# Roots by a power on GpSimd and one Newton round, and VectorE's order laid anew, in an audio tower on eight cores

## The chip, the cores and the metric

The kernel runs on the 8 cores of one Trainium2 chip; each core computes 8 of the 64 sequences, as 4 pairs, with no exchange between cores. The metric is the device time of the slowest core in microseconds; the time of a kernel is the median of its runs.

## The reference

Input x is 64 x 375 x 64. Two blocks follow, each with a residual branch:

```python
h = tok(x)                      # tanh layers, then a 15-tap convolution with stride 2: 64 x 188 x 64
h = h + attn0(layernorm(h))     # 32 heads of 2, rms-normed queries and keys, causal
h = h + moe(layernorm(h))       # 16 experts, 2 chosen; inside, its result is layer-normed with gamma and beta
h = h + attn1(layernorm(h))     # 8 heads of 8, layer-normed queries and keys, softmax over the top 30% (56 of 188)
h = h + ffn(layernorm(h))       # only the 93 highest-routed of 188 rows
```

Each layer norm, each rms norm and each head norm needs 1 / sqrt(variance + eps). Per pair of sequences these are the roots `a` (before attn0), `b` (queries and keys of attn0, 94 x 256 values), `c` (before the experts), `d` (inside them), `f` (before attn1), `g` (heads of attn1, 94 x 64 values) and `r` (before the last block). `a`, `c`, `d`, `f` and `r` are 94 x 4 values.

## The kernel before

Each engine has one instruction stream, written by hand; streams meet through semaphores. `Steps` and `Stages` turn the name of a step and a pair's number into the semaphore value to wait for. Even within VectorE a step that reads what the step ahead wrote waits for its semaphore.

The four pairs are pipelined. In its own period i the kernel runs, of pair i, the middle of attn0, the gate, the 16 experts, `mixed` and `norm_heads`; of pair i + 1 the scores of attn0; of pair i + 2 the token layers, `norm_tok` (root `a`), `roots0` and `scaled0` (root `b`); of pair i - 1 the scores of attn1 and the selection of its top values; of pair i - 2 the rest of attn1 and `back_norm` (root `r`). In period 0 there is no selection yet. After period 3 a drain and a tail finish what is left.

**The selection** (`first_max`, L1949, and `topk`, L1958) is by far VectorE's largest work: per pair 8 chunks of 3 tiles of 128 x 188, each in 7 rounds of MAX8 (L1968) and MATCH_REPLACE8 (L1973), the first MAX8 at L1953. They are 39 instructions a chunk and 312 a pair, of which VectorE may do any number between two steps of other work. `topk` is a generator; `fill(n)` (L2000) takes the next n instructions from it. `DVE_ORDER` and `DVE_BESIDE` (L196, L200) give the order of stages in a period, `FILLS` (L202) the number of selection instructions ahead of each stage, and `EACH` (L210) the number behind each dependent step inside a stage: 1 in most, 0 in `projected` (h1) and `norm_heads` (nh). `until` (L2008) takes more where a chunk must be done first.

**The roots on VectorE.** `rsqrt` (L1685) makes a guess by integer arithmetic on the bits (L1687) and calls `rounds` (L1693): three Newton rounds of three steps (L1696, L1699, L1702), each waiting for the one ahead. `centre` (L1706) makes mean and variance (L1709, L1714, L1718, L1720) and calls `rsqrt`; in `mixed` (L1889) the product with gamma stands between. Behind the root stands the product that uses it (L1735 for `a`, L1829 for `c`, L1906 for `d`, L1915 for `f`, L1945 for `g`, L1993 for `r`).

**Root `b`.** GpSimd's `squares` (L1449) makes the mean square plus eps (L1453, L1455), VectorE makes the guess (L1740); for pairs 0 and 1 VectorE then makes the rounds, for pairs 2 and 3 GpSimd's `roots0` (L1457) does, 12 instructions spread over the steps of the next attn0. `scaled0` (L1746, product at L1752) uses the root.

**GpSimd's order.** In a period it runs the residuals of queries and keys of pair i + 1 (`first_parts`, `second_parts`), some subtractions of the softmax weights (`kept1`, L1513), then `experts` (L1498): a product hp for each of 16 experts (L1507), with `squares` of pair i + 2 behind the product of expert 13; then 16 steps beside attn0 of pair i + 1 with `roots0`, `kept1` at steps 4, 5, 7, 12 and 14, and the gains and residuals of attn1. TensorE's down projection of an expert waits for its product.

TensorE and ScalarE follow `MIDDLE_ORDER` and fixed places beside experts and scores: the transposition of hn2 stands behind step 8 of attn0 of the next pair, `y0T` behind its last. The DMA queue (SP) loads the weights and x at the start and stores the output at the end.

Of the kernel before, what the change touches and what calls it, by code (L numbers as in the profile page):

```python
# [46 lines left out]
RSQRT_MAGIC = 1597463007.0  # L47
# [52 lines left out]
def newton(x):  # L100
    return [f"{x}_guess"] + [f"{x}_n{r}{c}" for r in range(3) for c in "abc"]


def ln_steps(x):
# [15 lines left out]
DVE_SCALE = ["b_guess", "qr", "qw", "qkp", "self", "negc"]  # L120
POOL_FIRST = ["ss", "sx"]
POOL_PARTS = ["rq1", "rk1", "rc1", "rq2", "rk2", "rc2"]
POOL_ROOTS = [f"rn{r}{c}" for r in range(3) for c in "abcd"]
DVE_ROOTS = [f"b_n{r}{c}" for r in range(3) for c in "abc"]
# [64 lines left out]
SQUARES_FIRST_AT = 12  # L189
# [50 lines left out]
def audio_tower(nc, dram, out):  # L240
    with ExitStack() as ctx:
# [71 lines left out]
        lnt = sb("lnt", [TP, 6, 4])  # L313
        hn0 = sb("hn0", [TP, 4, D])
# [107 lines left out]

        dve_r = Steps(sem("vector_first_roots"), DVE_ROOTS)
# [1006 lines left out]
        def _(pool):  # L1430
# [18 lines left out]
            def squares(i):  # L1449

                pool.wait_ge(*act_a.of("qk0s", i))
                sq2 = qk0s[:].rearrange("p k t (h d) -> p (k t h) d", d=2)
                pool.tensor_tensor(rx[:], sq2[:, :, 0], sq2[:, :, 1], ALU.add).then_inc(*pool_a.step("ss"))  # L1453
                pool.wait_ge(*pool_a.of("ss", i))
                pool.tensor_scalar(rx[:], rx[:], 1.0 / HD0, 1e-6, ALU.mult, ALU.add).then_inc(*pool_a.step("sx"))  # L1455

            def roots0(i):  # L1457

                y = rr[:]
                pool.wait_ge(*dve_a.of("b_guess", i))  # L1460
                for r in range(3):
                    pool.tensor_tensor(rt[:], y, y, ALU.mult).then_inc(*pool_a.step(f"rn{r}a"))
                    yield
                    pool.wait_ge(*pool_a.of(f"rn{r}a", i))
                    pool.tensor_tensor(rt[:], rt[:], rx[:], ALU.mult).then_inc(*pool_a.step(f"rn{r}b"))
                    yield
                    pool.wait_ge(*pool_a.of(f"rn{r}b", i))
                    pool.tensor_scalar(rt[:], rt[:], -0.5, 1.5, ALU.mult, ALU.add).then_inc(*pool_a.step(f"rn{r}c"))
                    yield
                    pool.wait_ge(*pool_a.of(f"rn{r}c", i))  # L1470
                    pool.tensor_tensor(y, y, rt[:], ALU.mult).then_inc(*pool_a.step(f"rn{r}d"))
                    yield
                    if r < 2:
                        pool.wait_ge(*pool_a.of(f"rn{r}d", i))
# [23 lines left out]
            def experts(i):  # L1498
# [4 lines left out]
                for e in range(E):  # L1503
# [67 lines left out]

            squares(0)
            first_keys()
            attention0(None, lambda n: n == SQUARES_FIRST_AT and squares(1))
            for i in range(PAIRS):
                for what in POOL_MIDDLE:
                    if what == "f1" and i + 1 < PAIRS:
                        first_parts(i + 1)
                    elif what == "f2" and i + 1 < PAIRS:
                        second_parts(i + 1)  # L1580
                    elif what[0] == "k" and i > 1:
# [5 lines left out]
                def beside(n):  # L1587
                    if n == GAINS1_AT:
# [22 lines left out]
            for t in range(2):  # L1611
                pool.wait_ge(order_known, 1 + t)
                pool.affine_select(earlier[:, t], earlier[:, t], [[-1, T]], ALU.is_gt, 0.0, base=TP * t, channel_multiplier=1)\
                    .then_inc(order_known, 1)

        @block.vector
        def _(dve):
# [7 lines left out]
            const(dve.memset(ones[:], 1.0))  # L1625
            const(dve.memset(hn1T_room[D:P], 0.0))
# [58 lines left out]
            def rsqrt(x, y, t, tag, i, steps, each):  # L1685

                dve.tensor_scalar(y.bitcast(I32), x.bitcast(I32), -0.5, RSQRT_MAGIC, ALU.mult, ALU.add)\  # L1687
                   .then_inc(*steps.step(f"{tag}_guess"))
                fill(each)
                dve.wait_ge(*steps.of(f"{tag}_guess", i))  # L1690
                rounds(x, y, t, tag, i, steps, each)

            def rounds(x, y, t, tag, i, steps, each):  # L1693

                for r in range(3):
                    dve.scalar_tensor_tensor(t, y, -0.5, y, ALU.mult, ALU.mult).then_inc(*steps.step(f"{tag}_n{r}a"))  # L1696
                    fill(each)
                    dve.wait_ge(*steps.of(f"{tag}_n{r}a", i))
# [486 lines left out]
```

## Time and profile before

| | |
|---|---|
| median of 3 runs | 755.97 us (754.79 to 756.43) |
| profiled execution, its own time | 755.97 us |
| its span, slowest core (core 5) | 754.4 us |
| spans of the 8 cores | 748.8 to 754.4 us |
| VectorE busy | 605.6 us (80%), 2849 instructions |
| TensorE busy | 466.6 us (62%) |
| ScalarE busy | 370.1 us (49%) |
| GpSimd busy | 173.0 us (23%), 195 instructions |
| DMA | mean 7 GB/s |

Busy time is the union of an engine's instructions; in VectorE's stream one instruction can begin before the one ahead of it has ended, so durations of single instructions add up to more. "Idle before" names who ended an engine's idle time. VectorE's row in the 40 slices of the span reads 6550441456599999889999998999999998999767, in tenths.

### The profile page before, as it was taken

The page shows a single profiled execution, that of the slowest core. Times are in us where ns is not written, and L with a number is a line of the kernel's source. Part 1 is how long each engine was busy: PE and PEld are TensorE (multiplying, and loading weights), DVE is VectorE, ACT ScalarE, POOL GpSimd, SP SyncE. Part 2 cuts the span into 40 slices and gives each one's busy share as a digit, 9 for nine tenths or more (in the row PEclk, how much of TensorE's full clock was granted, in tenths as well). Part 3 has the DMA queues.
Part 4 walks back from the last instruction along what each step waited for, and adds up shares of the span by engine and source line. Part 5 has one row for each costly group of instructions (what it writes and reads, how often), then busy time and mean ns, then how long its engine had stood idle before and what let it go on. Part 6 is the DMA issues. An engine that isn't in the chain of part 4 may idle for free.

```text
span 754.4 us, 14453 instructions; the slowest of 8 cores (748.8 to 754.4 us)
## 1 busy us (share of the span) xinstructions
PE 466.6 (62%) x3608; PEld 270.2 (36%) x3608; DVE 605.6 (80%) x2849; ACT 370.1 (49%) x843; POOL 173.0 (23%) x195
## 2 busy tenths in 40 slices
PE   3549849897448796534589895347954463565243
PEld 1326435344334354323334463223322231243121
DVE  6550441456599999889999998999999998999767
ACT  2134546645776474555763775456453760323111
POOL 4000022641202453320143113024323110022100
PEclk9956957969557898855587996559956555555555
DMA  6000000000000000000000000000000000000000
GB/s 197 9 1 1 2 1 1 1 2 3 0 2 2 0 3 2 1 1 1 2 2 0 2 3 2 1 2 0 1 1 1 2 1 0 1 0 2 0 5 16
DMA packets 1758, 5.17 MB, mean 7 GB/s; under 512 B 162, under 2 KB 1038, under 8 KB 1548
## 3 DMA queue, kind: packets, MB, share of 16 engines
q1 hardware_dynamic: 1676, 4.25, 1.8%
q8 instruction: 30, 0.49, 0.3%
q14 instruction: 52, 0.43, 0.2%
HBM read 3.86 MB, written 0.39 MB: 6 GB/s over the span
## 4 chain that ended last, share of the span: by engine, by line
DVE 45%; issue 25%; PE 16%; ACT 7%; POOL 3%; DVEq 1%; DMA 1%; ACTq 0%; POOLq 0%; SPq 0%
DVE w_s L1973 11%; DVE m L1968 8%; DVE m L1953 2%; DVE lnt L1699 2%; PE ps_s L625 2%; DVE lnt L1702 2%; DVE lnt L1696 1%; PE ps_s L720 1%; DVE stats L1709 1%; PE ps_y L649 1%; PE ps_s L634 1%; POOL e_s L1516 1%; PE ps_y L733 1%; ACT w_s L1261 1%; DVE cen L1718 1%
## 5 line engine op out<-in xcount | busy, mean ns | idle before, releaser
L1973 DVE MATCH_REPLACE8 w_s<-m,w_s 128x188 f32<-128x188 f32 x672 | 220.0, 333 | 0.3
L1968 DVE MAX8 m<-w_s 128x8 f32<-128x188 f32 x576 | 169.6, 337 | 0.0
L1516 POOL TENSOR_TENSOR e_s<-e_s,w_s 128x564 f32<-128x564 f32 x32 | 44.5, 1391 | 217.6 <-ACT w_s L1261 217.6
L1507 POOL TENSOR_TENSOR hp<-hrg 128x376 f32<-128x376 f32 x64 | 62.6, 989 | 118.6 <-ACT hrg L1198 118.4
L1160 ACT ACTIVATE e<-ps_s 128x752 f32<-128x752 f32 x64 | 51.0, 797 | 39.0 <-PE ps_y L653 31.4
L720 PE MATMUL ps_s<-hn1T,pack_up 128*128 128x376 f32 x128 | 61.8, 569 | 7.4 <-ACT w_s L1246 7.4
L842 PE MATMUL ps_u<-pack_tok,e_s 128*128 128x128 f32 x64 | 24.6, 384 | 66.2 <-POOL e_s L1516 49.2
L1269 ACT COPY pt<-ps_u 128x380 f32<-128x380 f32 x64 | 30.2, 471 | 60.8 <-PE ps_u L844 60.4
L854 PE MATMUL ps_v<-pt,vp 128*32 128x188 f32 (+2 forms) x384 | 40.0, 366 | 28.9 <-ACT pt L1269 28.7
L1196 ACT ACTIVATE hrg<-ps_s,pack_down 128x376 f32<-128x376 f32 x64 | 37.0, 578 | 41.4 <-PE ps_s L721 41.0
L1973 DVE MATCH_VALUE_LOAD w_s<-m,w_s 128x8 f32 x672 | 49.6, 74 | 0.0
L854 PEld LDWEIGHTS ps_v<-pt,vp 128*32 128x32 f32 x384 | 31.9, 146 | 41.5 <-issue 38.7
L1254 ACT ACTIVATE e_s<-w_s,nmax 128x188 f32<-128x188 f32 x96 | 36.3, 445 | 16.3 <-DVE nmax L1956 16.1
L625 PE MATMUL ps_s<-hidden_keys,ident_b 128*128 128x496 bf16 x128 | 43.2, 423 | 0.8 <-DVE kT L408 0.8
L1261 ACT ACTIVATE w_s<-w_s,nmax 128x188 f32<-128x188 f32 x96 | 36.4, 444 | 9.6 <-DVE w_s L1973 9.5
L649 PE MATMUL ps_y<-e,vp 128*32 128x188 f32 x512 | 37.9, 372 | 4.2 <-ACT e L1161 4.2
L1953 DVE MAX8 m<-w_s 128x8 f32<-128x188 f32 x96 | 27.4, 338 | 13.9 <-ACT w_s L1246 13.7
L842 PEld LDWEIGHTS ps_u<-pack_tok,e_s 128*128 128x128 f32 x64 | 9.3, 145 | 79.5 <-issue 78.4
L733 PE MATMUL ps_y<-hp,pack_down 128*64 128x376 f32 x128 | 30.0, 547 | 3.8 <-POOL hp L1507 3.7
L720 PEld LDWEIGHTS ps_s<-hn1T,pack_up 128*128 128x128 f32 x128 | 23.8, 215 | 23.7 <-issue 21.4
L634 PEld LDWEIGHTS ps_s<-qT,kT 15*128 15x128 bf16 x512 | 19.8, 100 | 31.7 <-issue 31.5
L1198 ACT COPY hrg<-ps_s 128x376 f32<-128x376 f32 x64 | 30.1, 470 | 0.0
(298 smaller groups left out, 1011.5 us busy)
## 6 DMA issues: line engine op xcount, KB each, us to landing
pack_up<-in_up SPq DMA_DIRECT2D x1, 1160.5 KB, 11.6
x_in<-in_x SPq DMA_DIRECT2D x4, 187.5 KB
pack_attn<-in_attn SPq DMA_DIRECT2D x1, 666.5 KB, 8.6
pack_down<-in_down SPq DMA_DIRECT2D x1, 585.5 KB, 12.6
out<-x_in SPq DMA_DIRECT2D x4, 94.0 KB
pack_tok<-in_tok SPq DMA_DIRECT2D x1, 322.0 KB, 4.6
pack_taps<-in_taps SPq DMA_DIRECT2D x1, 275.4 KB
hsum<-in_rows SPq DMA_DIRECT2D x1, 2.5 KB
```

The source lines that it names most:

```text
L625: pe.matmul(ps_s[n % 2][:, b, 0:2 * UNIT], ident_b[:], hidden_keys[:].unsqueeze(1).broadcast_to([P, 2, UNIT]), start=True, stop=False, ski ...
L649: pe.matmul(ps_y[32 * c:32 * c + 32, T * u:T * u + T], vp0[0][:, u, w], e0[:, n % 2, c, 0:T], start=(m == 0), stop=False, skip_group_check ...
L720: pe.matmul(bank(e % 2)[:, 0:2 * T], w1e[:, e, :], hn1T_room[:], start=True, stop=True)
L733: pe.matmul(ps_y[r:r + D, 0:2 * T], w2e[:, e, :], hp[:, e % RING, :], start=(e == 1), stop=(e >= E - 2), skip_group_check=True).then_inc(* ...
L854: last = pe.matmul(ps_v[32 * g:32 * g + 32, T * u + n0:T * u + n1], vp1[m][:, u, 32 * h:32 * h + 32], pt[m][:, at:at + n1 - n0], start=(j ...
L1160: act.activation(dst[:, :, :, 0:T], src[:, :, :, 0:T], ACT.Exp)
L1261: last = act.activation(w_s[:, k, t, :], w_s[:, k, t, :], ACT.Exp, bias=nmax[:, k, t:t + 1])
L1507: pool.tensor_tensor(hp[:, e % RING, :], hr[:, e % RING, :], hg[:, e % RING, :], ALU.mult).then_inc(*pool_f.step(f"hp{e}"))
L1516: pool.tensor_tensor(e_s[:, k], e_s[:, k], w_s[:, k], ALU.subtract).then_inc(*pool_t.step(f"kept{k}"))
L1953: dve.max(m8[:, k, t, :], w_s[:, k, t, :]).then_inc(*dve_s.step(f"m{k}t{t}"))
L1968: dve.max(m8[:, k, t, :], w_s[:, k, t, :]).then_inc(*dve_t.step(f"k{k}r{r}m{t}"))
L1973: dve.match_replace(w_s[:, k, t, :], m8[:, k, t, :], w_s[:, k, t, :], NEG)\
```

## The change

- The guess is gone. Once VectorE has the variance, GpSimd raises it to the power -0.5 (`power`, a TENSOR_TENSOR with ALU.pow against a tile of -0.5), and VectorE runs one Newton round (three steps) in place of three. `b` gets its power inside `squares`, and one round in place of three: on VectorE for pairs 0 and 1, on GpSimd for pairs 2 and 3 (4 instructions in place of 12).
- The powers have places in GpSimd's order: `a` of pair i + 2 behind the product of expert 9 and `r` of pair i - 2 behind that of expert 12, `c` between the first and the second residuals, `d`, `f` and `g` at steps 2, 5 and 11 beside attn0; in period 0 and ahead of it `a` of pairs 0 and 1 at the start and at step 11.
- A tile of -0.5 of 94 x 256 is set at the start by one more memset of VectorE.
- `FILLS` now has a number for every dependent step, in the order in which VectorE meets them, in place of `EACH`, and `until` is gone: the number of selection instructions at each place is fixed by the list.

```diff
-RSQRT_MAGIC = 1597463007.0
...
 def newton(x):
-    return [f"{x}_guess"] + [f"{x}_n{r}{c}" for r in range(3) for c in "abc"]
+    return [f"{x}_{c}" for c in ("na", "nb", "nc")]
...
-POOL_FIRST = ["ss", "sx"]
+POOL_FIRST = ["ss", "sx", "b_pow"]
...
-SQUARES_FIRST_AT = 12
+POW_FIRST_AT, SQUARES_FIRST_AT = 11, 12
...
-POOL_MIDDLE = ["f1", "f2", "k5", "k6", "k7"]
+POOL_MIDDLE = ["f1", "wc", "f2", "k5", "k6", "k7"]
+POW_AT = {"a": 9, "r": 12}
+POWS_AT = {2: "d", 5: "f", 11: "g"}
...
-DVE_ORDER = [
-    "yn", "m0", "m1", "a0", "a1", "h1", "a2", "lg", "m2", "m3", "a3", "G", "m4", "m5", "m6", "a4", "a5", "a6",
-    "m7", "a7"
+DVE_ORDER = ["yn", "m0", "m1", "h1", "lg", "m2", "m3", "G", "m4", "m5", "m6", "m7"]
...
+FILLS = [
+    [],
+    [0, 0, 0, 0, 0, 0, 0, 1, 1, 2, 1, 1, 1, 12, 1, 0, 0, 0, 0, 1, 1, 0, 1, 0, 1, 2, 1, 1, 0, 1, 1, 1, 1, 1, 1, 0,
+     1, 0, 1, 4, 1, 18, 1, 58, 0, 0, 1, 1, 10, 1, 1, 1, 45, 0, 1, 1, 1, 1, 1, 1, 1, 1, 1, 1, 1, 2, 1, 1, 1, 21, 1,
+     1, 1, 1, 1, 2, 1, 1, 1],
...
-EACH = {"nt": 1, "h1": 0, "lg": 1, "G": 1, "mx": 1, "nh": 0, "bn": 1}
...
                 pool.tensor_scalar(rx[:], rx[:], 1.0 / HD0, 1e-6, ALU.mult, ALU.add).then_inc(*pool_a.step("sx"))
+                pool.wait_ge(*pool_a.of("sx", i))
+                pool.tensor_tensor(rr[:], rx[:], minus_half[:], ALU.pow).then_inc(*pool_a.step("b_pow"))
+
+            def power(x, i):
+
+                pool.wait_ge(*(dve_a if x == "a" else dve_b if x == "r" else dve_f).of(f"{x}_var", i))
+                src, dst, n = (n1[:, 3, :], n1[:, 4, :], 64) if x == "g" else (lnt[:, 3, :], lnt[:, 4, :], 4)
+                pool.tensor_tensor(dst, src, minus_half[:, 0:n], ALU.pow).then_inc(*pool_w.step(f"{x}_pow"))
...
-                for r in range(3):
-                    pool.tensor_tensor(rt[:], y, y, ALU.mult).then_inc(*pool_a.step(f"rn{r}a"))
...
+                pool.wait_ge(*pool_a.of("b_pow", i))
+                pool.tensor_tensor(rt[:], y, y, ALU.mult).then_inc(*pool_a.step("rna"))
...
                         kept1(i - 2, KEPT_LATE[e])
+                    if e == POW_AT["a"] and i + 2 < PAIRS:
+                        power("a", i + 2)
                     if e == FIRST_SQUARES and i + 2 < PAIRS:
                         squares(i + 2)
+                    if e == POW_AT["r"] and i > 1:
+                        power("r", i - 2)
...
+                    elif what == "wc":
+                        power("c", i)
...
                 def beside(n):
+                    if n in POWS_AT:
+                        power(POWS_AT[n], i)
...
+            const(dve.memset(minus_half[:], -0.5))
...
-            def rsqrt(x, y, t, tag, i, steps, each):
-
-                dve.tensor_scalar(y.bitcast(I32), x.bitcast(I32), -0.5, RSQRT_MAGIC, ALU.mult, ALU.add)\
-                   .then_inc(*steps.step(f"{tag}_guess"))
-                fill(each)
-                dve.wait_ge(*steps.of(f"{tag}_guess", i))
-                rounds(x, y, t, tag, i, steps, each)
-
-            def rounds(x, y, t, tag, i, steps, each):
-
-                for r in range(3):
...
+            def rsqrt(x, y, t, tag, i, steps):
+
+                dve.wait_ge(*pool_w.of(f"{tag}_pow", i))
+                rounds(x, y, t, tag, i, steps)
+
+            def rounds(x, y, t, tag, i, steps):
+
+                dve.scalar_tensor_tensor(t, y, -0.5, y, ALU.mult, ALU.mult).then_inc(*steps.step(f"{tag}_na"))
+                fill()
+                dve.wait_ge(*steps.of(f"{tag}_na", i))
+                dve.tensor_tensor(t, t, x, ALU.mult).then_inc(*steps.step(f"{tag}_nb"))
+                fill()
+                dve.wait_ge(*steps.of(f"{tag}_nb", i))
+                dve.scalar_tensor_tensor(y, t, 1.5, y, ALU.add, ALU.mult).then_inc(*steps.step(f"{tag}_nc"))
...
-            def fill(n):
...
+            picks = chain(*(topk(i, k) for i in range(PAIRS) for k in range(CHUNKS)))
+            due = [iter(())]
+
+            def fill():
+
+
+                for _ in range(next(due[0], 0)):
+                    next(picks)
```

## Rows read from the trace of the kernel before

**Rows 1.** The page: busy time, share of the span and instructions of each engine.

```profile
PE 466.6 (62%) x3608; PEld 270.2 (36%) x3608; DVE 605.6 (80%) x2849; ACT 370.1 (49%) x843; POOL 173.0 (23%) x195
```

**Rows 2.** Busy time by stretch; columns: stretch, length, engines, clock, DMA share, GB/s.

```profile
0.00:202.00 202.00, 138.95 (x1250) 80.97 (x1250) 90.81 (x297) 97.24 (x196) 49.06 (x67) 0.78 0.07 20
202.00:711.00 509.00, 310.12 (x2296) 180.17 (x2296) 487.26 (x2474) 265.71 (x634) 121.52 (x124) 0.67 0.01 1
```

**Rows 3.** Waits of VectorE from 202 to 711 us: total, times, longest.

```profile
DVE m L1953 <- ACT w_s L1246: 6.8, 3, 3.3
```

**Rows 4.** Timeline of VectorE, root `r` of pair 3: start, duration, instruction.

```profile
728.18 0.16 DVE L1720 TENSOR_SCALAR lnt<-mv 94x4 f32<-94x4 f32 x1
...
731.08 0.42 DVE L1993 TENSOR_TENSOR hn<-cen,lnt 94x256 f32<-94x256 f32 x1
```

**Rows 5.** Timeline of VectorE, steps of root `r` of pair 2 between selections.

```profile
643.52 0.14 DVE L1699 TENSOR_TENSOR lnt<-lnt 94x4 f32<-94x4 f32 x1
643.58 0.08 DVE L1973 MATCH_VALUE_LOAD w_s<-m,w_s 128x8 f32 x1
643.90 0.15 DVE L1702 SCALAR_TENSOR_TENSOR lnt<-lnt 94x4 f32<-94x4 f32 x1
```

**Rows 6.** Instruction groups of VectorE, 202 to 711 us: count, busy us, mean ns, idle.

```profile
L1699 DVE TENSOR_TENSOR lnt<-lnt 94x4 f32<-94x4 f32 x39 | 10.9, 280 | 1.1 <-issue 0.2
L1696 DVE SCALAR_TENSOR_TENSOR lnt<-lnt 94x4 f32<-94x4 f32 x39 | 8.9, 228 | 0.9
L1687 DVE TENSOR_SCALAR lnt<-lnt 94x4 int32<-94x4 int32 x13 | 4.3, 333 | 0.3
L1699 DVE TENSOR_TENSOR n<-n 94x64 f32<-94x64 f32 x9 | 2.0, 221 | 0.9
L1740 DVE TENSOR_SCALAR qk0s<-rx 94x256 int32<-94x256 int32 x1 | 0.5, 523 | 0.0
```

**Rows 7.** Timelines of VectorE and GpSimd around 286 us.

```profile
286.12 1.13 DVE L1699 TENSOR_TENSOR lnt<-lnt 94x4 f32<-94x4 f32 x1
...
285.86 1.38 POOL L1516 TENSOR_TENSOR e_s<-e_s,w_s 128x564 f32<-128x564 f32 x1 [1.70 <-ACT w_s L1261]
```

**Rows 8.** Instruction groups of GpSimd and VectorE over the whole span.

```profile
L1462 POOL TENSOR_TENSOR qk0s<-qk0s 94x256 f32<-94x256 f32 x6 | 3.6, 608 | 0.4
...
L1626 DVE MEMSET hn1T<- 64x376 f32 x1 | 0.4, 372 | 0.1
```

**Rows 9.** Timelines of GpSimd and VectorE, root `b` of pair 0.

```profile
36.37 0.40 POOL L1455 TENSOR_SCALAR rx<-rx 94x256 f32<-94x256 f32 x1 [0.17 <-POOL rx L1453]
...
42.00 0.69 DVE L1752 TENSOR_TENSOR qk<-qk,qk0s 94x512 f32<-94x512 f32 x1
```

**Rows 10.** Timelines of TensorE, VectorE and GpSimd, 94 to 102 us.

```profile
94.00 0.61 PE L804 MATMUL ps_x<-pack_tok,y 128*94 128x128 f32 x4 [0.73 <-ACT y L1167]
...
100.62 0.16 DVE L1720 TENSOR_SCALAR lnt<-mv 94x4 f32<-94x4 f32 x1
...
101.30 0.73 POOL L1494 TENSOR_TENSOR e<-e,zq 94x256 f32<-94x256 f32 x1 [2.03 <-ACT zq L1132]
```

**Rows 11.** Timeline of TensorE, end of the experts of pair 0.

```profile
143.73 0.35 PE L789 MATMUL ps_x<-pack_tok,hn 94*128 94x94 f32 x2 [1.34 <-DVE hn L1735]
...
151.38 0.85 PE L733 MATMUL ps_y<-hp,pack_down 128*64 128x376 f32 x4 [2.30 <-POOL hp L1507]
```

**Rows 12.** Timelines of VectorE and TensorE, hn2 of pair 0.

```profile
167.31 0.42 DVE L1915 TENSOR_TENSOR hn<-cen,lnt 94x256 f32<-94x256 f32 x1
...
170.32 0.38 PE L789 MATMUL ps_x<-pack_tok,hn 94*128 94x94 f32 x2
```

**Rows 13.** Timelines of VectorE and TensorE, root `g` of pair 0.

```profile
177.16 0.19 DVE L1941 TENSOR_SCALAR n<-n 94x64 f32<-94x64 f32 x1
...
180.81 0.69 DVE L1945 TENSOR_TENSOR hrg<-hrg,n 94x512 f32<-94x512 f32 x1
...
188.27 1.06 PE L804 MATMUL ps_x<-pack_tok,y 128*94 128x128 f32 x4 [2.16 <-ACT y L1167]
```

More of the change, by code:

```diff
@@ L119 @@
 DVE_TOK = ln_steps("a") + ["hn0"]
-DVE_SCALE = ["b_guess", "qr", "qw", "qkp", "self", "negc"]
-POOL_FIRST = ["ss", "sx"]
+DVE_SCALE = ["qr", "qw", "qkp", "self", "negc"]
+POOL_FIRST = ["ss", "sx", "b_pow"]
 POOL_PARTS = ["rq1", "rk1", "rc1", "rq2", "rk2", "rc2"]
-POOL_ROOTS = [f"rn{r}{c}" for r in range(3) for c in "abcd"]
-DVE_ROOTS = [f"b_n{r}{c}" for r in range(3) for c in "abc"]
+POOL_ROOTS = ["rna", "rnb", "rnc", "rnd"]
+DVE_ROOTS = newton("b")
+POOL_POWS = "acdfgr"
 PE_ATTEND = [x for n in range(18) for x in ([f"sc{n}"] if n < 16 else []) + ([f"pv{n - 2}"] if n >= 2 else [])]
@@ L1570, in attention0, with beside_first @@
                     pass
+            power("a", 0)
             squares(0)
             first_keys()
-            attention0(None, lambda n: n == SQUARES_FIRST_AT and squares(1))
+            def beside_first(n):
+                if n == POW_FIRST_AT:
+                    power("a", 1)
+                if n == SQUARES_FIRST_AT:
+                    squares(1)
+            attention0(None, beside_first)
             for i in range(PAIRS):
@@ L1604, in _ @@
                 kept1(PAIRS - 2, k)
+            power("r", PAIRS - 2)
             keep(PAIRS - 1)
@@ L1614, in _ @@
                     .then_inc(order_known, 1)
+            power("r", PAIRS - 1)
         @block.vector
@@ L1710, in centre @@
                 last.then_inc(*steps.step(f"{tag}_st"))
-                fill(each)
+                fill()
                 dve.wait_ge(*steps.of(f"{tag}_st", i))
@@ L1715, in centre @@
                 last.then_inc(*steps.step(f"{tag}_mv"))
-                fill(each)
+                fill()
                 dve.wait_ge(*steps.of(f"{tag}_mv", i))
@@ L1724, in centre @@
                 dve.wait_ge(*steps.of(f"{tag}_var", i))
-                rsqrt(lnt[:, 3, :], lnt[:, 4, :], lnt[:, 5, :], tag, i, steps, each)
+                rsqrt(lnt[:, 3, :], lnt[:, 4, :], lnt[:, 5, :], tag, i, steps)
             def over(x, n=D):
@@ L1820, in projected @@
             def projected(i):
-                each = EACH["h1"]
                 dve.wait_ge(*pe_f.of("proj0", i))
@@ L1889, in mixed @@
             def mixed(i):
-                each = EACH["mx"]
                 dve.wait_ge(*pe_f.of("moeT", i))
@@ L1895, in mixed @@
                 dve.tensor_tensor(my[:], hn1[:], v, ALU.add).then_inc(*dve_f.step("ma"))
-                fill(each)
+                fill()
                 dve.wait_ge(*dve_f.of("ma", i))
@@ L1995, in back_norm @@
                 dve.tensor_tensor(hsum[:, i], h3[:], hn3[:], ALU.add).then_inc(*dve_b.step("hsum"))
-            selections, ended = [], set()
-            def fill(n):
-                while n and selections:
-                    if next(selections[0], None) is None:
-                        selections.pop(0)
-                    else:
-                        n -= 1
-            def until(i, k):
-                while i >= 0 and (i, k) not in ended:
-                    fill(1)
+            picks = chain(*(topk(i, k) for i in range(PAIRS) for k in range(CHUNKS)))
[3 more added lines that the diff above has]
+                    next(picks)
             def middle(i):
+                due[0] = iter(FILLS[i])
                 own = {"yn": attended, "h1": projected, "lg": gates, "G": gate_weights}
-                for what, n in zip(DVE_ORDER, FILLS[i]):
+                for what in DVE_ORDER:
+                    fill()
                     if what in own:
                         if i < PAIRS:
-                            fill(n)
                             own[what](i)
                     elif i:
-                        until(i - 2, int(what[1:]))
-                        fill(n)
-                        if what[0] == "m":
-                            first_max(i - 1, int(what[1:]))
-                        else:
-                            selections.append(topk(i - 1, int(what[1:])))
+                        first_max(i - 1, int(what[1:]))
             def beside(i):
@@ L2032, in beside @@
                           "mx": (mixed, i), "nh": (norm_heads, i), "sc": (scaled0, i + 2)}
-                for what, n in zip(DVE_BESIDE, FILLS[i][len(DVE_ORDER):]):
+                for what in DVE_BESIDE:
                     stage, pair = stages[what]
-                    if what == "ba":
-                        until(pair, CHUNKS - 1)
-                    fill(n)
+                    fill()
                     if 0 <= pair < PAIRS:
```

127 lines of the change are left out of this document (55 added, 72 removed), and 12 rows, old and new, of the table FILLS.

## The prediction

> **What bounds the kernel now.** I read the page's busy shares first: VectorE works 605.6 of 754.4 us, more than any other engine [rows 1]. That is an average, so I cut the span into three stretches [rows 2]. From 0 to 202 us nothing can be selected yet: VectorE is busy 90.8 of 202 us and what counts is the length of chains through all engines. From 202 to 711 us it is busy 487.3 of 509. Of the 21.7 us between, only 6.8 are its longest group of waits for another engine, for new scores [rows 3]; most of the rest is the short gap between dependent steps. So in this stretch its own work is the bound. From 711 us on it is a chain again. The granted clock of TensorE is 0.78 and 0.67 in the first two; I keep it as it is.
>
> The sum is made against the profiled execution, whose 755.97 us is also the median of the three runs; 0.2% (1.5 us) is about what a measurement of this kernel can tell from no change.
>
> **What a root costs today.** In the open, one layer-norm root takes from the end of `var` (728.18 + 0.16 = 728.34) to the product at 731.08: 2.74 us, ten steps of 0.16 with 0.10 between, 0.264 each [rows 4]. Between selections it is cheaper: a step of 0.14 us is followed 0.06 us later by the next selection, so the two overlap by 0.08; the selection takes 0.32 us, from 643.58 to 643.90, up to the next step [rows 5].
>
> **202 to 711 us.** Here lie 13 layer-norm roots (39 instructions on each of three lines) and three roots of 64 (9 each) [rows 6]. Two thirds of the rounds go: 2/3 of 10.9 + 8.9 + 8.9 is 19.1 us (the third line, another 39, is taken like the second); for the 64s 2/3 of three times 2.0 is 4.0 (one of three equal rows stands there). The guesses go too: 4.3 us for 13, some 0.6 for the three of 64, taken from their steps, and 0.5 for the one of 256. Raw sum 28.5. Ten of the 13 roots are interleaved, so 70 removed steps gave back 0.08 each: minus 5.6. Three `c` roots and three `g` roots are not (EACH is 0), 42 steps with 0.10 of idle behind each: plus 4.2. That is 27.1 us less. The new list also lays a selection behind the steps of `projected` and `norm_heads`, which had none: 4 + 6 steps and 2 x 3 remaining Newton steps in each of three pairs, less a few at zero, by 0.10 of idle: plus 4.
>
> Against it stand 16 new waits for GpSimd. A power is queued behind what GpSimd has ahead of it: `a` behind product 9, `r` behind product 12, `c` behind the first residuals, `f` behind the first subtraction of the softmax weights, and it holds back the rest, since GpSimd waits for `var` in order. The list leaves 2 selections behind `var` of `c`, 2 or 3 for `g`, 1 and the gamma product for `d`; 2 selections are 0.64 us. If a power of 4 takes 0.3 us and the two hand-overs 0.1 each, that covers it. For waits that it doesn't cover, and for points that VectorE now reaches before TensorE and ScalarE have what it needs, I take off 8.2 us: 0.2 for each of the 16, and 5 for as much again as most of today's 6.8. Net 22.9.
>
> A step with two operands also waits for GpSimd: one of 0.14 us took 1.13 us, from 286.12 to 287.25, while a subtraction ran there from 285.86 to 287.24 [rows 7]. The Trainium skill (SBUF — State Buffer, Who interferes with whom) says the same as a rule: a VectorE instruction with two SBUF inputs contends with a GpSimd instruction that reads SBUF, and the loser is blocked for all of it. By that rule the gamma product, issued just behind the start of the `d` power, would wait for it, 0.3 us in three pairs, and the sum would be 0.9 us less than without it; selections have one such input and would run on.
>
> **What a power costs.** No row has one. The nearest is a multiplication on GpSimd with the same operands, 608 ns for 94x256 [rows 8]: the low end. For the high end the three rounds that it takes part in replacing ran 12 such instructions, 7.3 us; nothing excludes more. I take 2.5 us for 256, four multiplications, nearer to the low end, because its row has the same form; 0.8 for 64 and 0.3 for 4. The ends for the range are 0.6, 0.25 and 0.15, and 7.3, 1.9 and 0.4.
>
> **0 to 202 us.** Root by root, in the order of the chain:
> `a` of pair 0: 2.74 becomes 0.10 + 0.3 + 0.10 + three steps, 0.79, so 1.45 less; the new memset, ahead of it on VectorE, takes back 0.25 (372 ns for 376 columns [rows 8], so 256/376 of it). Gain 1.2.
> `b` of pair 0: from GpSimd's end at 36.77 to the product at 42.00, 5.23 us [rows 9]: a guess and nine steps of 0.525. It becomes 0.10 + p + 0.10 + 1.57, where p is the power of 256. Gain 3.46 - p, 0.96 at 2.5.
> `b` of pair 1 would gain the same, but the next work has other gates. TensorE ends `y0T` only at 94.61, and VectorE goes on with it at once; and GpSimd, in order, has the power of `c` ahead of the second residuals: `var` ends at 100.78 and they start at 101.30 now [rows 10]. So 0.2 is left of it and of `c` of pair 0. A p over 3.46 would be felt in full, though.
> `a` of pair 2: TensorE waits 1.34 us for its product [rows 11]. The root is 3 us shorter there, so 1.3 is gained.
> `b` of pair 2: its power goes in front of products 14 and 15 of pair 0, and TensorE waits 2.30 us for the last one [rows 11]. All of p is lost, 2.5.
> `d` and `f` of pair 0 gain nothing: the product of `f` ends at 167.73 and TensorE takes it up at 170.32, at a fixed place among its scores [rows 12].
> `g` of pair 0: from 177.35 to 180.81, 3.46 us, becomes 0.20 + 0.8 + three steps of 0.325; gain 1.5, within the 2.16 us for which TensorE then waits for `y` [rows 13].
> Sum: 1.2 + 0.96 + 0.2 + 1.3 - 2.5 + 1.5 = 2.7.
>
> **From 711 us.** The root of `r` of pair 3, in the open: 1.75 - 0.3 = 1.45 less [rows 4].
> Nothing is issued to SP or another DMA queue anew or elsewhere. GpSimd's own rounds, 24 instructions for pairs 2 and 3, become 8, off the path.
>
> Total: 2.7 + 22.9 + 1.45 = 27.0, hence 729.
>
> **Rivals.**
> Forecast, 0.50: 729. With the ends of the powers and of the waits its own range is 716 to 752 (at p = 7.3 the gain left is 23.2 - 5 x 3.84 = 4.0, as counted under the slow power).
> The list doesn't fit, 0.20: VectorE is in time ahead of TensorE and ScalarE, and waits. The interleaved steps, 70 by (0.24 - 0.08) = 11 us, come back as idle, and 3 more at GpSimd's queue: 743. For it: VectorE's order is fixed, and 6.8 us already go to scores. Against: VectorE is idle for 21.7 of 509 us now, gaps and all, and selections of the last pair run on alone to 711, so saved time passes through.
> The low ends hold, 0.12: p 0.6, no new waits. 7.1 before 202 us, 22.9 + 8.2 = 31.1, and 1.6: 39.8, so 716.
> The power is long, 0.13, slower: its place is `squares`, where `b` stands in front of the two last products, and the roots of pairs 0 and 1. From 2.5 up, a microsecond of p costs one at `b` of pair 0, one at pair 2, one at pair 3 and, by a quarter each, one at the four `g`; over 3.46 a fifth at pair 1. At 3.46 the gain is 23.2; 23.2 / 5 = 4.6 more, so it decides from p = 8.1. At p = 12 it is 19.5 us slower: 775. For it: GpSimd's rows show plain arithmetic only, and no row bounds a power from above. Against: it needs 13 times a multiplication.
> Nothing in sum, 0.05: p near 8, about 756, half of it within 0.2%. That the change doesn't do what it says is no case of weight: the steps are counted in the code.
>
> **How the numbers follow.** The likeliest case gives 729. The range goes down to 716, the low ends, and up to 752, the high end of the power, past the second case; left out are the slow power, the nothing case and a little below, under 2 in 10. Faster by over 0.2%: 0.50 + 0.20 + 0.12 and a part of the last, 0.83; within 0.2% 0.03; slower 0.14.
>
> **What would show it.** The powers' rows on GpSimd: 0.3, 0.8 and 2.5 us. VectorE from 202 us to the last selection: some 23 us shorter, with 48 Newton steps in place of 144 and under 20 us of waits, those for GpSimd's power few and short. The first selection about 3 us earlier. The time between the last selection and the end shorter by 1.5. The forecast is wrong if the power of 256 is over 5 us, if VectorE's waits in the middle grow by over 15 us, or if TensorE's wait for the last product of pair 0 grows by other than p.

## The result, and the profile after

The changed kernel takes 937.84 us (median; 934.98 to 939.03) where the kernel before takes 755.38 on the same chip: a ratio of 1.2409, 95% interval 1.2373 to 1.2445. It is 182 us slower. 729 us was forecast, in a range of 716 to 752.

The page of the profile after, the line of the engines' busy shares, and from its slices VectorE and GpSimd (40 slices of 23.4 us, a digit is the busy share in tenths):

```profile
PE 468.0 (50%) x3608; PEld 272.2 (29%) x3608; DVE 567.5 (61%) x2666; ACT 368.9 (39%) x843; POOL 390.3 (42%) x207
...
DVE  6103100411022699803578998789999599999957
...
POOL 4693098237964303795461244441262611101110
```

VectorE's own work fell as intended, from 605.6 to 567.5 us [rows 1]. But GpSimd worked 390.3 us, where before it worked 173.0, and the high digits in its row stand over low ones in VectorE's. The instruction groups of GpSimd in the trace after (line, operation, tiles and shapes, count | busy us in all, mean ns of one | idle before, and its releaser) say what it worked at:

```profile
L1463 POOL TENSOR_TENSOR qk0s<-rx,minus_half 94x256 f32<-94x256 f32 x4 | 165.0, 41250 | 0.6
...
L1469 POOL TENSOR_TENSOR n<-n,minus_half 94x64 f32<-94x64 f32 x4 | 42.2, 10546 | 33.5 <-DVE n L1958 33.5
L1469 POOL TENSOR_TENSOR lnt<-lnt,minus_half 94x4 f32<-94x4 f32 x20 | 20.6, 1032 | 133.4 <-DVE lnt L1745 133.4
```

These are the powers. One of 94x256 takes 41.25 us; 2.5 was forecast, with 7.3 as the upper end. One of 94x64 takes 10.55 (0.8 forecast, end 1.9) and one of 94x4 1.03 (0.3, end 0.4). A multiplication of the largest shape takes 0.608 us [rows 8], so the power takes 68 times as long. (That one reads one tile twice; with the power's own two tiles a multiplication takes 0.720 us in e_mult below, which is still a factor of 57.) The 28 powers hold GpSimd for 227.8 us.

They are felt in the waits of VectorE, here over the whole span (line that waited <- what released it: us in all, times, longest):

```profile
DVE yn L1913 <- PE ps_x L762: 97.2, 3, 54.9
DVE qk0s L1721 <- POOL qk0s L1463: 94.3, 2, 47.2
DVE n L1721 <- POOL n L1469: 40.7, 4, 10.8
DVE lnt L1721 <- POOL lnt L1469: 22.0, 18, 4.5
```

The first row names TensorE, but TensorE itself stood still, as the timelines of the four `b` roots show (start, us, engine, line, operation; in brackets the idle time before it and its releaser). Pairs 0 and 1:

```profile
34.56 41.25 POOL L1463 TENSOR_TENSOR qk0s<-rx,minus_half 94x256 f32<-94x256 f32 x1
...
75.92 0.42 DVE L1721 SCALAR_TENSOR_TENSOR qk0s<-qk0s 94x256 f32<-94x256 f32 x1 [47.23 <-POOL qk0s L1463]
...
119.99 41.25 POOL L1463 TENSOR_TENSOR qk0s<-rx,minus_half 94x256 f32<-94x256 f32 x1
...
161.35 0.42 DVE L1721 SCALAR_TENSOR_TENSOR qk0s<-qk0s 94x256 f32<-94x256 f32 x1 [47.06 <-POOL qk0s L1463]
...
167.24 0.55 PE L795 MATMUL ps_x<-pack_tok,yn 94*128 94x94 f32 x2 [39.66 <-DVE yn L1832]
```

Pairs 2 and 3, where the power stands in `squares`, ahead of the last products of an expert pass:

```profile
223.64 41.24 POOL L1463 TENSOR_TENSOR qk0s<-rx,minus_half 94x256 f32<-94x256 f32 x1
264.86 1.90 POOL L1518 TENSOR_TENSOR hp<-hrg 128x376 f32<-128x376 f32 x2
...
266.91 1.52 PE L739 MATMUL ps_y<-hp,pack_down 128*64 128x376 f32 x4 [43.17 <-POOL hp L1518]
...
387.41 41.25 POOL L1463 TENSOR_TENSOR qk0s<-rx,minus_half 94x256 f32<-94x256 f32 x1
...
430.68 1.52 PE L739 MATMUL ps_y<-hp,pack_down 128*64 128x376 f32 x4 [41.59 <-POOL hp L1518]
...
435.25 0.42 DVE L1913 TENSOR_TENSOR yn<-hn,ps_x 94x256 f32<-94x256 f32 x1 [41.72 <-PE ps_x L762]
```

TensorE waits 43.17 us at the very place that waited 2.30 before [rows 11]. The last line is the one to look at: VectorE stood idle for 41.72 us, though there was selection work to do. Its last step before was a MAX8 of a chunk (393.20 us), and the next MAX8 of that chunk runs right behind `yn`, at 435.59, without a wait. But VectorE's order is laid when the program is written, and `yn` stood next in it.

The span by stretch, cut at the first selection (317.95 us) and after the last one, in the trace after (stretch, its length, busy us and counts of PE, PEld, DVE, ACT, POOL, granted clock, DMA share, GB/s), against the stretches of before [rows 2]:

```profile
0.00:318.00 318.00, 135.44 (x1243) 79.46 (x1244) 68.64 (x217) 91.52 (x182) 182.31 (x66) 0.69 0.04 13
318.00:893.00 575.00, 315.05 (x2304) 183.62 (x2304) 472.92 (x2380) 270.32 (x648) 204.60 (x136) 0.64 0.00 1
893.00:935.20 42.20, 17.55 (x62) 9.10 (x62) 25.89 (x71) 7.11 (x14) 3.41 (x5) 0.50 0.03 10
```

Before, the first selection starts at 196.13 us and the last ends at 711.66; after, the last ends at 893.04. The first selection is thus 121.8 us later; from the first to the last it takes 575.1 us where it took 515.5, so 59.6 more; the end is 0.6 shorter. Together 180.8, the difference of the spans of 935.2 and 754.4. The granted clock fell a little, from 0.78 and 0.67 to 0.69 and 0.64. TensorE's busy time hardly grew (466.6 to 468.0), and the other seven cores of the changed kernel, with a granted clock of 0.78 or 0.79 up to there, start their first selection at 315.6 to 320.2 us all the same. So this is not where the time went.

### The profile page after: what moved, and what is told of

It reads as the page before. It is cut to its first block, busy times and chain, and to the rows that moved or that the text cites. A ratio compares the mean times of both kernels' runs of the same rounds, so it can differ in the third digit from the quotient of the medians.

```text
span 935.2 us, 14134 instructions; the slowest of 8 cores (930.0 to 935.2 us)
## 1 busy us (share of the span) xinstructions
PE 468.0 (50%) x3608; PEld 272.2 (29%) x3608; DVE 567.5 (61%) x2666; ACT 368.9 (39%) x843; POOL 390.3 (42%) x207
## 4 chain that ended last, share of the span: by engine, by line
issue 24%; PE 24%; DVE 23%; POOL 18%; ACT 9%; DVEq 1%; DMA 0%; POOLq 0%; ACTq 0%; SPq 0%
POOL qk0s L1463 9%; DVE w_s L1990 6%; DVE m L1985 5%; POOL n L1469 5%; PE ps_s L726 4%; PE ps_s L631 2%; PE ps_y L739 2%; POOL e_s L1531 1%; PE ps_y L655 1%; PE ps_s L640 1%; ACT w_s L1267 1%; POOL lnt L1469 1%; PE ps_v L860 1%; DVE m L1970 1%; ACT e_s L1260 1%
## 5 line engine op out<-in xcount | busy, mean ns | idle before, releaser
L1985 DVE MAX8 m<-w_s 128x8 f32<-128x188 f32 x576 | 169.8, 340 | 0.1
L1463 POOL TENSOR_TENSOR qk0s<-rx,minus_half 94x256 f32<-94x256 f32 x4 | 165.0, 41250 | 0.6
L1469 POOL TENSOR_TENSOR lnt<-lnt,minus_half 94x4 f32<-94x4 f32 x20 | 20.6, 1032 | 133.4 <-DVE lnt L1745 133.4
L726 PE MATMUL ps_s<-hn1T,pack_up 128*128 128x376 f32 x128 | 59.6, 551 | 9.9 <-ACT w_s L1252 9.9
L1267 ACT ACTIVATE w_s<-w_s,nmax 128x188 f32<-128x188 f32 x96 | 36.2, 442 | 64.6 <-DVE w_s L1990 64.5
L1469 POOL TENSOR_TENSOR n<-n,minus_half 94x64 f32<-94x64 f32 x4 | 42.2, 10546 | 33.5 <-DVE n L1958 33.5
L1990 DVE MATCH_VALUE_LOAD w_s<-m,w_s 128x8 f32 x672 | 51.6, 77 | 0.0
L1202 ACT ACTIVATE hrg<-ps_s,pack_down 128x376 f32<-128x376 f32 x64 | 37.0, 578 | 34.5 <-PE ps_s L727 34.0
L631 PE MATMUL ps_s<-hidden_keys,ident_b 128*128 128x496 bf16 x128 | 46.5, 452 | 1.0 <-DVE kT L413 0.8
L613 PE MATMUL ps_u<-ident_b,zq 94*128 94x94 bf16 x72 | 7.1, 279 | 69.3 <-DVE zq L1803 45.5
```

What stands on the lines that cost most here:

```text
L631: pe.matmul(ps_s[n % 2][:, b, 0:2 * UNIT], ident_b[:], hidden_keys[:].unsqueeze(1).broadcast_to([P, 2, UNIT]), start=True, stop=False, ski ...
L726: pe.matmul(bank(e % 2)[:, 0:2 * T], w1e[:, e, :], hn1T_room[:], start=True, stop=True)
L1463: pool.tensor_tensor(rr[:], rx[:], minus_half[:], ALU.pow).then_inc(*pool_a.step("b_pow"))
L1469: pool.tensor_tensor(dst, src, minus_half[:, 0:n], ALU.pow).then_inc(*pool_w.step(f"{x}_pow"))
L1985: dve.max(m8[:, k, t, :], w_s[:, k, t, :]).then_inc(*dve_t.step(f"k{k}r{r}m{t}"))
L1990: dve.match_replace(w_s[:, k, t, :], m8[:, k, t, :], w_s[:, k, t, :], NEG)\
```

## Experiments

All medians below stand beside one of 756.0 us for the kernel before on the same chip, and all edits are made to the changed kernel unless it is said otherwise. The theory: only the powers make the kernel slow, each by its own length, and the rest of the change does what was forecast. The rival: the new order is itself a bad fit.

**e_mult: every power becomes a multiplication.** Work, waits and order stay.

```
-  pool.tensor_tensor(rr[:], rx[:], minus_half[:], ALU.pow)...
+  pool.tensor_tensor(rr[:], rx[:], minus_half[:], ALU.mult)...
-  pool.tensor_tensor(dst, src, minus_half[:, 0:n], ALU.pow)...
+  pool.tensor_tensor(dst, src, minus_half[:, 0:n], ALU.mult)...
```

> GpSimd's power becomes a multiplication of the same tiles in all 28 places; nothing else is touched. The roots, and all values after them, are therefore other numbers. Theory (the length of the powers is the whole loss, the rest of the change works as forecast): 256 columns take about 0.61 us in place of 41.25, 64 columns about 0.25 in place of 10.54, the first selection starts some 7 us before the 196.1 us of the kernel before, and the time is 716 us, 710 to 724. Rival (the new order of VectorE or the queue of GpSimd costs the gain too): 743 us or more, with over 20 us of new waits of VectorE in the middle.

Measured: 722.08 us, ratio 0.9551 (0.9535 to 0.9566). The windows of its trace, cut at its first and its last selection:

```profile
0.00:187.60 187.60, 136.68 (x1242) 79.33 (x1242) 68.21 (x216) 91.01 (x182) 45.27 (x66) 0.89 0.07 22
187.60:679.20 491.60, 307.95 (x2304) 181.64 (x2304) 470.83 (x2380) 270.24 (x648) 123.25 (x136) 0.66 0.01 1
679.20:720.00 40.80, 17.55 (x62) 9.12 (x62) 25.87 (x71) 7.11 (x14) 2.59 (x5) 0.50 0.03 10
```

The first selection comes 8.5 us earlier than before, the middle is 23.9 shorter (515.5 to 491.6), and the end, from 679.2 to its span of 720.6, 1.3 (42.7 to 41.4). The granted clock of the first stretch is higher here, 0.89 where the slowest core before had 0.79, but that is not the gain: three cores of this run with 0.82 there start their first selection at 182.9 us, earlier than the slowest core. The rival falls: removing steps and the new order are worth 34 us if a power costs as little as a multiplication. Against the changed kernel this run differs in nothing but the operation of 28 instructions (and so in the values behind them), and it is 215.8 us faster.

**e_4 and e_4g: the widths one by one.** In e_4 the powers of 256 and 64 become subtractions of the same shapes (0.61 and 0.29 us) and those of 4 stay; e_4g has the powers of 64 as well.

```
-  pool.tensor_tensor(rr[:], rx[:], minus_half[:], ALU.pow)...
+  pool.tensor_tensor(rr[:], rx[:], rx[:], ALU.subtract)...
 (e_4 alone:)
-  pool.tensor_tensor(dst, src, minus_half[:, 0:n], ALU.pow)...
+  pool.tensor_tensor(dst, src, *((src, ALU.subtract) if x == "g" else (minus_half[:, 0:n], ALU.pow)))...
```

> The changed kernel with the powers of root b and of root g replaced by a subtraction of the tile from itself, so that these two roots are zero and all values after them other numbers; the powers of 4 stay. Theory (costs add up by place): against the kernel with a multiplication everywhere (722.1 us) the powers of 4 add some 0.65 us at each of 11 roots in the middle and 0.8 at a of pair 0, at a of pair 1 and at r of pair 3: 731 us, 728 to 735. Rival (short powers are hidden): 722 to 724.

> As e_4, with the powers of 64 back in root g (only root b is zero). Theory: each of the four g powers, 10.54 us, stands in the open, as nothing but 2 or 3 selections lies behind it: e_4 plus 33 to 41 us, 768 us, 762 to 773; and the changed kernel lies above this by four times the power of 256, 160 to 170 us. Rival (the powers of b and g hide one another, the sum doesn't come out): under 755, or a rest to the changed kernel of under 150 us.

Measured: 735.82 us (0.9732; 0.9703 to 0.9761) and 776.07 (1.0264; 1.0241 to 1.0287). e_4 is 0.8 us above its range and e_4g 3.1 above its, but e_4g lies in the 33 to 41 us expected over e_4, and the steps between the runs are:

| step | powers added | each longer than its stand-in by | product | measured |
|---|---|---|---|---|
| e_mult to e_4 | 20 of 94x4 | 1.03 - 0.22 | 16.2 | 13.7 |
| e_4 to e_4g | 4 of 94x64 | 10.54 - 0.29 | 41.0 | 40.3 |
| e_4g to the changed kernel | 4 of 94x256 | 41.25 - 0.61 | 162.6 | 161.8 |

The measured steps also hold what the stand-ins differ by: those of the wide powers are 0.6 us shorter in e_4 than in e_mult, in sum. So nearly the whole length of the powers, width by width, is in the time of the kernel: 215.8 of 219.8 us.

**e_b_back, e_bg_back: the wide roots go back to a guess and three rounds**, b alone, then b and g; the new order and the other powers stay. In short, for b:

```
-POOL_FIRST = ["ss", "sx", "b_pow"]
+POOL_FIRST = ["ss", "sx"]
-DVE_ROOTS = newton("b")
+DVE_ROOTS = [f"b_n{r}{c}" for r in range(3) for c in "abc"]
 (e_bg_back:)
-POOL_POWS = "acdfgr"
+POOL_POWS = "acdfr"
```

> Only root b goes back to the guess and three rounds; the powers of 4 and of 64 and the new order stay. Theory (length of the powers): the four powers of 41.25 us are gone; first selection at about 202 us (196.1 - 0.5 - 1.3 + 8.3 for the power of g), the three later g powers leave 7 to 8 us of idle each, the 13 layer-norm roots give 15 to 20 us: about 765 us, 758 to 775. Rival (the order itself costs): 785 us or more.

> Roots b and g go back to the guess and three rounds; only the powers of 4, 1.0 us each, and the new order stay. Theory (length of the powers): short powers hide behind the selections laid behind them but for some 0.5 us at c and 0.3 at d: about 734 us, 728 to 742, first selection at about 194 us. Rival (the order or the queue in front of GpSimd's powers costs): 750 us or more.

Measured: 781.95 us (1.0346; 1.0328 to 1.0363) and 748.58 (0.9892; 0.9869 to 0.9915). Both lie above their ranges, 17.0 and 14.6 us over the times that were expected. The difference between them, 33.4, is four powers of 64 less the work of four guesses and eight rounds; most of the miss is common to both. 6.1 us of it is already in e_mult, expected at 716 and measured at 722.1. VectorE's waits in the middle of e_bg_back, 196 to 700 us, show another part:

```profile
DVE m L2008 <- ACT w_s L1258: 9.8, 11, 1.7
DVE lnt L1750 <- POOL lnt L1475: 8.5, 11, 1.6
```

The powers of 4 were thought to be hidden behind two or three selections. They are not: eleven waits take 8.5 us there. The `b` and `g` steps that are back are worth 12.8 us (748.6 less 735.8 of e_4, which leaves them out). The rest of the miss was not told apart.

**e_order: the new order alone**, with a guess and three rounds at every root. The steps that are back are followed by a selection as before, except in `c` and `g`; the one at the guess stands behind the wait for it, and so doesn't cover that gap.

> All roots go back to the guess and three rounds, no power is left; only the new order of VectorE stays (of the layer norms other than c the added steps are followed by one selection each, taken off the next long stretch, as they were before). Theory (the order is worth only the gaps it fills): 751 us, 746 to 756. Rival (the order itself is slower): 765 us or more.

Measured: 751.15 us (0.9935; 0.9917 to 0.9953), as expected. The order is worth 4.9 us. With e_bg_back at 748.6, powers in place of guesses and rounds at the 20 narrow roots are worth 2.6 us, little over what the two intervals leave. If the parts add up, that is 16.3 for the steps that go (751.2 - 748.6 + 13.7) less the 13.7 of the table above for the powers.

**e_cover: longer cover for the power of 4.** e_bg_back with two more selections behind each `var`, taken from the long stretch that comes next in the list.

```
                 fill()
+                ahead(2 if (tag, i) != ("r", PAIRS - 1) else 0)
```

> The kernel with roots b and g by the guess (only powers of 4 left), and two more selections laid behind var of each layer norm, taken off the next long stretch. Theory (a power of 4 with its hand-overs takes 1.2 us and the list leaves 0.64 us of cover, so each of the 11 waits of VectorE for it in the middle, 8.5 us together, is missing cover): these waits fall under 2 us and the time is 741.5 us, 739 to 745. Rival (the wait is GpSimd's queue, whatever VectorE does meanwhile, or the saved idle comes back elsewhere): 747 us or more.

Measured: 742.3 us (0.9822; 0.9801 to 0.9844), as expected and 6.3 below e_bg_back. VectorE's waits in the same stretch:

```profile
DVE m L2009 <- ACT w_s L1258: 9.8, 12, 1.7
DVE lg L1895 <- PE ps_x L709: 6.3, 3, 2.7
...
DVE lnt L1750 <- POOL lnt L1475: 0.3, 2, 0.2
```

8.5 us of waits for the power became 0.3; 1.7 us came back in the wait for `lg`, which was 4.6 in e_bg_back. This is the fastest version of the study that computes the reference, 13.7 us below the kernel before.

**e_cover_g: cover for the steps of g too**, one selection behind each of the seven steps of g that are back.

```
                 if r == 2:
                     fill()
+                else:
+                    ahead(1)
```

> As e_cover, and one selection behind each of the seven added steps of root g (guess and two rounds), which stood in the open: 21 steps in three pairs, each 0.33 us in the open and about 0.14 between selections, so some 4 us less than e_cover: 737.5 us, 735 to 741. Rival (g stands on a chain of the other engines that the selections lengthen): the same as e_cover or more.

Measured: 744.43 us (737.38 to 744.88; ratio 0.9831, 0.9799 to 0.9864). No gain is shown: five of the six runs lie above e_cover's median, one 4.9 below it, and the expected 737.5 is missed. VectorE's waits for TensorE and GpSimd grew. From 196 to 700 us, beside the waits of e_cover, of which `rec` had 1.7 us once and `lnt` 0.3:

```profile
DVE rec L1872 <- PE ps_x L816: 4.5, 2, 3.3
DVE lnt L1753 <- POOL lnt L1475: 1.5, 3, 1.1
```

This is the rival's side: saved idle comes back elsewhere. A likely reason is that the root of g stands on the way to scores and products, and that a selection put between its steps makes each later by 0.24 us [rows 5] while it saves 0.10; this was not tested by itself.

**e_b23_one, e_b23_split: can a long power be hidden at all?** In both, b of pairs 2 and 3 has the power at the head of its steps on GpSimd (`roots0`), beside the scores, and b of pairs 0 and 1 has none; the rest is e_bg_back. The one has a single power of 256, the other 16 of 16 columns with other work between them.

```
+                w = 256 // PIECES
+                for k in range(PIECES):
+                    at = slice(w * k, w * k + w)
+                    pool.tensor_tensor(rr[:, at], rx[:, at], minus_half[:, at], ALU.pow)...
+                    yield
```

> As e_bg_back (748.6 us), but root b of pairs 2 and 3 by one power of 256 columns, 41.25 us, at the first of the 16 steps beside the scores in place of the first rounds on GpSimd. Theory (a long power costs by what stands behind it in GpSimd's order: here the power of d, which VectorE then waits for): about 35 us in the first period and 20 to 30 in the second: 805 us, 785 to 820. Rival (GpSimd is idle for half of the time, so only its sum counts): 749 to 755.

> As e_b23_one, with the power of 256 cut into 16 powers of 16 columns, one at each of the 16 steps, 2.9 us each. GpSimd works longer in sum (47 in place of 41 us a pair). Theory (place, not sum): d and f wait for three pieces each and not for all; the root is ready some 15 us late in the first period and about in time in the second: 768 us, 758 to 780, 25 us or more below e_b23_one. Rival (the sum of GpSimd's time counts): the same as e_b23_one or slower.

Measured: 819.84 us (1.0852; 1.0827 to 1.0878) and 790.86 (1.0465; 1.0441 to 1.049). The first adds 71.3 us to e_bg_back for 82.5 us of powers: at the upper end of what was expected, as both were felt nearly in full, where 20 to 30 us were expected of the second. The first selection comes 34.5 us later than in e_bg_back and the stretch from it to the last selection is 36.2 longer. It is the queue on GpSimd that carries the delay on. In e_b23_one's timelines, GpSimd and then VectorE:

```profile
305.92 41.25 POOL L1486 TENSOR_TENSOR qk0s<-rx,minus_half 94x256 f32<-94x256 f32 x1 [5.57 <-DVE qk0s L1799]
348.74 1.01 POOL L1476 TENSOR_TENSOR lnt<-lnt,minus_half 94x4 f32<-94x4 f32 x1
```

```profile
308.30 0.40 DVE L1962 TENSOR_TENSOR yn<-cen,pack_attn 94x256 f32<-94x256 f32 x1
349.85 0.28 DVE L1755 SCALAR_TENSOR_TENSOR lnt<-lnt 94x4 f32<-94x4 f32 x1 [41.15 <-POOL lnt L1476]
```

A narrow root of another layer, 1.01 us long, stands behind the wide power, and VectorE waits 41.15 us for it. In pieces the longest such wait is 6.9 us, and 29.0 us come back, so place counts and not the sum. But 790.9 is 10.9 us above the range expected for e_b23_split; VectorE's waits over the whole of e_b23_split:

```profile
DVE qk L1817 <- POOL qk0s L1498: 38.5, 2, 21.8
DVE lnt L1755 <- POOL lnt L1476: 38.5, 18, 6.9
```

92.6 us of pieces are still more than GpSimd has room for beside the scores before b's result is due, and VectorE waits 38.5 us for that result, where some 15 were expected; the waits of the 18 narrow roots take as much again (20.4 in e_bg_back).

**e_prices: the power by itself.** The kernel before, with a few single instructions at the end of GpSimd's program, timed from one run (757.16 us).

```
+            for rows, n, op in ((TP, 4, ALU.mult), (TP, 4, ALU.pow), (TP, 8, ALU.pow), (TP, 16, ALU.pow),
+                                (TP, 32, ALU.pow), (P, 16, ALU.pow), (16, 16, ALU.pow)):
+                pool.tensor_tensor(price_y[0:rows, 0:n], price_x[0:rows, 0:n], price_e[0:rows, 0:n], op)...
```

> The kernel before with single instructions on GpSimd at its very end, each waiting for the one ahead, on a tile of 0.37 and exponents of -0.5: a multiplication of 94x4, then powers of 94x4, 94x8, 94x16, 94x32, 128x16 and 16x16, and a power of 94x16 on a tile of 1.0. Theory (a price by the element of a partition, 0.36 + 0.160 n us): 0.2 for the multiplication, then 1.0, 1.6, 2.9, 5.5, 2.9, 2.9 and 2.9. Rival (by the number of values, or by their size): 128x16 a third over 94x16, 16x16 far under it, or the tile of 1.0 much shorter.

Its instruction groups on GpSimd (the columns as above; line 1632 is a power of a tile of ones, the others of one of 0.37):

```profile
L1626 POOL TENSOR_TENSOR price_y<-price_x,price_e 94x32 f32<-94x32 f32 x1 | 5.4, 5422 | 0.1
L1626 POOL TENSOR_TENSOR price_y<-price_x,price_e 16x16 f32<-16x16 f32 x1 | 3.1, 3093 | 0.1
L1626 POOL TENSOR_TENSOR price_y<-price_x,price_e 94x16 f32<-94x16 f32 x1 | 3.0, 3047 | 0.1
L1626 POOL TENSOR_TENSOR price_y<-price_x,price_e 128x16 f32<-128x16 f32 x1 | 3.0, 2972 | 0.1
L1632 POOL TENSOR_TENSOR price_y<-price_x,price_e 94x16 f32<-94x16 f32 x1 | 2.9, 2898 | 0.4 <-POOL price_x L1629 0.4
L1626 POOL TENSOR_TENSOR price_y<-price_x,price_e 94x8 f32<-94x8 f32 x1 | 1.6, 1637 | 0.1
```

From 1.03 us at 4 columns to 41.25 at 256 the slope is (41.25 - 1.03) / 252 = 0.160 us a column, with 0.39 at its foot; the line gives 2.9 for 16 and 5.5 for 32, where 3.05 and 5.42 were measured. 16, 94 or 128 partitions cost the same within 5%, and another value differs by 5%.

## Why the prediction was wrong

**The step that failed is "what a power costs".** "I take 2.5 us for 256", between 0.6 and 7.3. The upper end was argued as what the three rounds cost, "nothing excludes more", and a price that nothing excludes was then left out of the range. A multiplication was taken for the nearest row because its row has the same form. It was not quite with "the same operands", since that row reads one tile twice, but this is worth 0.11 us (0.608 against 0.720 in e_mult). What counts is what is computed on them, and no row of before showed anything like it. The upper end was 5.7 times too low for 256, 5.6 for 64 and 2.6 for 4.

**The chain was right, and so was the rival's mechanism.** TensorE's wait for the last product of pair 0 grew by 40.9 us (2.30 to 43.17), nearly p. "The power is long", at 0.13, named `squares` and the roots of pairs 0 and 1, and said that over 3.46 us each microsecond of p costs five. Its rule with the measured price: a gain of 23.2 at 3.46, less 5 x (41.25 - 3.46), is 165.8 us slower; with 20 powers of 4 at 1.03 in place of 0.3, 14.6 more: 936.4 us. 937.8 were measured; that it comes so near is in part luck, as the rule takes all powers of 4 as felt in full, and 8.2 us for new waits as well. It was priced at p = 12, so the forecast of the rival, 775, fell short too, as did "it needs 13 times a multiplication", held against it: 68 times were measured.

**What the change removes was sized well.** e_mult, with prices near the low ends, measures each part: before the first selection 8.5 us gained (7.1 reckoned for the low end), in the middle 23.9 (net 22.9 forecast; 31.1 without new waits), at the end 1.3 (1.45, and 1.6 at the low end). Its sum of 34 lies between the 27 of the forecast and the 39.8 of the low end. The middle agrees as a sum only. VectorE's busy time there fell by 20.8 us (491.6 to 470.8), where 28.5 less the overlap of 5.6 was reckoned, and its idle time by 3.1, where gaps of 8.2 and waits of 8.2 were to cancel. The waits did grow, but not where the 0.2 for each power put them. The longest groups of VectorE's waits from the first selection to the last are, before and then in e_mult:

```profile
DVE m L1953 <- ACT w_s L1246: 13.7, 5, 5.2
DVE rec L1808 <- PE ps_u L804: 2.7, 1, 2.7
DVE lg L1836 <- PE ps_x L697: 0.4, 1, 0.4
```

```profile
DVE m L1970 <- ACT w_s L1252: 14.7, 13, 5.3
DVE lg L1856 <- PE ps_x L703: 4.6, 3, 2.0
DVE qk L1939 <- PE ps_x L772: 1.8, 1, 1.8
```

The wait for scores rose by 1.0 us only (the 6.8 of [rows 3] leaves out two waits before 202 us), the one of the gate `lg` for TensorE by 4.2, `qk` is new, and for GpSimd's multiplications the view has 0.2 us. All groups together are 17 us before and 24 in e_mult, so 7 where 8.2 was deducted.

**The new order fits**, so the second rival (743) is off as a price: e_order gained 4.9 us, near the 4 us put down for the selections laid behind the steps that had none. Its mechanism, VectorE in time ahead of TensorE, is there in small, in the waits for `lg`.

**The cover for the power of 4 was not enough.** "2 selections are 0.64 us. If a power of 4 takes 0.3 us and the two hand-overs 0.1 each, that covers it." The condition failed: 1.03 + 0.2 less 0.64 leaves 0.6 us at each, and e_bg_back shows eleven waits of 0.8 on average; e_cover took them away.

**`b` of pair 3** has no term in the forecast's sum, though the rival counts a microsecond of p there from 2.5 up; so the sum left out the first 2.5 us, without a reason. The rival's count was right: the trace after has a wait of 41.7 us in the middle of VectorE's densest stretch, since its order doesn't change when one of its inputs is late.

**Expectations of the runs.** The same optimism came back twice. For e_b_back and e_bg_back the wait at the narrow roots was taken as mostly covered, for e_b23_one the second power as hidden in part, and for e_b23_split b's result as late by 15 us and not by 38.5. For e_cover_g the gap after a step was counted as gain without what the chain behind it loses.

## What to carry to other kernels

An operation that no row of the trace shows has no upper price; before it is put 28 times on a chain, put it once at the idle end of an engine's program and read its row, as in e_prices. Where the order of the engines is fixed, as here, a long instruction cost nearly its length through what was queued behind it, however much other work there was elsewhere: the cover must stand in the order of the waiting engine itself, and be as long as the instruction and its two hand-overs (8.5 us of waits became 0.3 with two more selections at each). When a change is slower, swap the new operation for a cheap one of the same shape first: one run told the price of the operation here (216 us) from the worth of the rest (34 us gained).

## What the runs showed of the hardware

A power on GpSimd is priced by columns: 1.64, 3.05 and 5.42 us for 8, 16 and 32, and the same for 16 and 128 partitions (3.09 and 2.97). That makes 0.16 us a column, where a multiplication of 256 columns takes 0.608 us in all [rows 8]. The Trainium skill (GPSIMD Engine Reference, Engine selection) puts GpSimd at about half of VectorE's speed for elementwise work with two inputs. For the multiplication this case's rows agree roughly: 720 ns with two different tiles in e_mult, beside 420 ns on VectorE for a multiplication of the same shape with two tiles (L1724 in the trace after), 1.7 times as long. For the power no such factor holds, since it takes 41.25 us.

While GpSimd computed powers, VectorE's steps with two operands were not held up over their length, which rows 7 had shown beside a subtraction (1.13 us in place of 0.14). In the lines of e_b23_one above, a product of two tiles on VectorE takes 0.40 us at 308.30, inside a power that runs on GpSimd from 305.92 to 347.17; before, its mean was 0.41. In e_prices seven instructions, the last six of them powers, ran on GpSimd back to back; beside them stand VectorE's steps in the timeline:

```profile
717.18 18.26 POOL L1626 TENSOR_TENSOR price_y<-price_x,price_e 94x4 f32<-94x4 f32 x7
...
729.89 0.16 DVE L1714 SCALAR_TENSOR_TENSOR lnt<-lnt 94x4 f32<-94x4 f32 x1
...
731.99 0.16 DVE L1720 SCALAR_TENSOR_TENSOR lnt<-lnt 94x4 f32<-94x4 f32 x1
```

All nine steps of the root take 0.16 us, as in the open before [rows 4]. The Trainium skill (SBUF — State Buffer, Who interferes with whom) has the loser blocked for the whole instruction; by that rule a step would have waited for the rest of the power beside it, which was one of the 16-column ones of 3 us each. It is the measurement that decides here. The gamma product (L1919 in the trace after) also takes 0.41 us on average with the `d` power beside it, and at 438.03 us it starts behind that power (437.94) and takes 0.41 too. So the 0.9 us that the prediction set beside its sum by that rule did not arise. How a power differs from a subtraction in this was not tried.
